# Two relu layers: relu into the rounded part, bias on TensorE, low part from PSUM

## The diff under test

The biases of l1 and f1 come in as a small array of 33 rows (rows 0 and 32 hold the bias, the rest zero). GpSimd rounds it once, and puts the rest that rounding leaves in row 32. For each chunk TensorE adds the bias first, by one matmul of 33 rows against ones, into the bank that the layer's products then add to. ScalarE's relu writes the rounded part directly, and VectorE makes the low part in one operation, max(PSUM, 0) minus the rounded part. TensorE's program also takes l2 and the two halves of f1 in another order.

```diff
+        bias_row = sb("bias_row", [BIAS_ROWS, 2, P], F32R)
+        ones_row = sb("ones_row", [BIAS_ROWS, P], F32R)
...
+            sp.dma_start(bias_raw[:, :, :], t["bias"]).then_inc(ld_bias, 16)      # SyncE
...
+            pool.wait_ge(ld_bias, 16)                                              # GpSimd
+            g.tensor_copy(bias_row[:, :, :], bias_raw[:, :, :]).then_inc(bias_ok, 1)
+            pool.wait_ge(bias_ok, 1)
+            low = BIAS_ROWS - 1
+            g.tensor_tensor(bias_row[low:, :, :], bias_raw[low:, :, :], full(bias_row[low:, :, :]),
+                            ALU.subtract).then_inc(bias_ok, 1)
+            pool.wait_ge(bias_ok, 2)
...
             for c in range(NCH):                                                   # ScalarE
                 act.wait_ge(l1_mm, c + 1)
-                a.activation(bs1[:, cs(c)], ps[:, 4 + c, :], ACT.Relu, bias=vec[:, BL1:BL1 + 1]).then_inc(l1_ok, 1)
+                a.activation(tr[:, 0, cs(c)], ps[:, 4 + c, :], ACT.Relu).then_inc(l1_hi, 1)
...
-                a.activation(bs1[:, cs(c)], ps[:, 4 + c, :], ACT.Relu, bias=vec[:, BF1:BF1 + 1]).then_inc(f1_ok, 1)
+                a.activation(tr[:, 0, cs(c)], ps[:, 4 + c, :], ACT.Relu).then_inc(f1_hi, 1)
...
+            v.tensor_scalar(ones_row[:, :], ones[0:BIAS_ROWS, :], float(P), None, ALU.mult).then_inc(ones_row_ok, 1)
...
+            def relu_low(hi_sem, lo_sem, c):                                       # VectorE
+                dve.wait_ge(hi_sem, c + 1)
+                v.scalar_tensor_tensor(tr[:, 1, cs(c)], ps[:, 4 + c, :], 0.0, full(tr[:, 0, cs(c)]), ALU.max,
+                                       ALU.subtract).then_inc(lo_sem, 1)
             for c in range(NCH):
-                split(l1_ok, l1_hi, l1_lo, bs1, lambda c: parts(tr, c), c)
+                relu_low(l1_hi, l1_lo, c)
             for c in range(NCH):
                 split(l2_ok, l2_hi, l2_lo, bs3, lambda c: parts(lr, c), c)
             for c in range(NCH):
-                split(f1_ok, f1_hi, f1_lo, bs1, lambda c: parts(tr, c), c)
+                relu_low(f1_hi, f1_lo, c)
...
-            for c in range(NCH):                                                   # TensorE
-                wait_split(pe, x2_lo, c)
-                mm3(ps[:, 4 + c, :], pair(w1, 0), parts(xr, c)).then_inc(l1_mm, 1)
-            for c in range(NCH):
+            def bias(c, j):
+                row = ones_row[:, :].rearrange("p (n c) -> p n c", n=1).broadcast_to([BIAS_ROWS, TPC, P])
+                m.matmul(ps[:, 4 + c, :].rearrange("p (n c) -> p n c", c=P), bias_row[:, j, :], row, start=True, stop=False)
+
+            def l2(c):
                 wait_split(pe, l1_lo, c)
                 mm3(ps[:, c, :], pair(w1, 1), parts(tr, c)).then_inc(l2_mm, 1)
-            for c in range(NCH):
-                mm3(ps[:, 4 + c, :], pair(w1, 2), parts(xr, c), stop=False)
+            def f1_of_x(c):
+                bias(c, 1)
+                mm3(ps[:, 4 + c, :], pair(w1, 2), parts(xr, c), start=False, stop=False)
+
+            def f1_of_l2(c):
                 wait_split(pe, l2_lo, c)
                 mm3(ps[:, 4 + c, :], pair(w1, 3), parts(lr, c), start=False).then_inc(f1_mm, 1)
+            for c in range(NCH):
+                pe.wait_ge(x2_ok, c + 1)
+                bias(c, 0)
+                wait_split(pe, x2_lo, c)
+                mm3(ps[:, 4 + c, :], pair(w1, 0), parts(xr, c), start=False).then_inc(l1_mm, 1)
+            l2(0); l2(1); f1_of_x(0); l2(2); f1_of_x(1); l2(3)      # one call a line in the kernel
+            f1_of_l2(0); f1_of_x(2); f1_of_l2(1); f1_of_x(3); f1_of_l2(2); f1_of_l2(3)
```

More of the change, by code:

```diff
@@ L42 @@
 NSMALL = GAIN_COL + 1
+BIAS_ROWS = 33
 def build(nc, t, out):
@@ L151, in build @@
         products = l_f32[0:32, 0, :]
+        bias_raw = l_f32[0:BIAS_ROWS, 0, 0:2 * P].rearrange("p (j c) -> p j c", c=P)
         magnitudes = l_f32[:, 1, :]
@@ L184, in build @@
                              "y2_var", "y2_ln", "y2_rs")]
[L185 to L188, removed]
+        ld_bias, bias_ok, ones_row_ok = [sem(n) for n in ("ld_bias", "bias_ok", "ones_row_ok")]
+        x2_ok, x2_hi, l1_mm, l1_hi, l2_mm, l2_ok, l2_hi = [
+            sem(n) for n in ("x2_ok", "x2_hi", "l1_mm", "l1_hi", "l2_mm", "l2_ok", "l2_hi")]
+        f1_mm, f1_hi, xt_mm, xt_ok, xt_hi, d_mm, d_min, d_exp, d_ln, d_ok, d_ps = [
+            sem(n) for n in ("f1_mm", "f1_hi", "xt_mm", "xt_ok", "xt_hi", "d_mm", "d_min", "d_exp", "d_ln",
                              "d_ok", "d_ps")]
@@ L1143, in _ @@
             pe.wait_ge(w1_lo, 1)
-            for c in range(NCH):
-                wait_split(pe, x2_lo, c)
-                mm3(ps[:, 4 + c, :], pair(w1, 0), parts(xr, c)).then_inc(l1_mm, 1)
-            for c in range(NCH):
+            def bias(c, j):
+                row = ones_row[:, :].rearrange("p (n c) -> p n c", n=1).broadcast_to([BIAS_ROWS, TPC, P])
+                m.matmul(ps[:, 4 + c, :].rearrange("p (n c) -> p n c", c=P), bias_row[:, j, :], row, start=True, stop=False)
+            def l2(c):
                 wait_split(pe, l1_lo, c)
                 mm3(ps[:, c, :], pair(w1, 1), parts(tr, c)).then_inc(l2_mm, 1)
-            for c in range(NCH):
-                mm3(ps[:, 4 + c, :], pair(w1, 2), parts(xr, c), stop=False)
+            def f1_of_x(c):
+                bias(c, 1)
+                mm3(ps[:, 4 + c, :], pair(w1, 2), parts(xr, c), start=False, stop=False)
+            def f1_of_l2(c):
                 wait_split(pe, l2_lo, c)
                 mm3(ps[:, 4 + c, :], pair(w1, 3), parts(lr, c), start=False).then_inc(f1_mm, 1)
+            pe.wait_ge(bias_ok, 2)
+            pe.wait_ge(ones_row_ok, 1)
+            for c in range(NCH):
[3 more added lines that the diff above has]
+                mm3(ps[:, 4 + c, :], pair(w1, 0), parts(xr, c), start=False).then_inc(l1_mm, 1)
+            l2(0)
+            l2(1)
+            f1_of_x(0)
+            l2(2)
+            f1_of_x(1)
+            l2(3)
+            f1_of_l2(0)
+            f1_of_x(2)
+            f1_of_l2(1)
+            f1_of_x(3)
+            f1_of_l2(2)
+            f1_of_l2(3)
             for c in range(NCH):
@@ L1374, in layout @@
     w_ssm[:, 6, 96:96 + NS] = d["L1_attn_W2"]
+    bias = _np.zeros((BIAS_ROWS, 2, P), _np.float32)
+    for r in (0, BIAS_ROWS - 1):
+        bias[r, 0] = d["L1_attn_bl1"].reshape(-1)
+        bias[r, 1] = d["L1_attn_bf1"].reshape(-1)
     state = _np.zeros((96, P), _np.float32)
@@ L1393, in layout @@
         "state": state,
+        "bias": bias,
         "w_mlp": w_mlp,
```

## What the kernel has to compute

```python
lifted = jnp.tanh(jax.nn.relu(x @ Wl1 + bl1) @ Wl2 + bl2)
combined = jnp.concatenate([x, lifted], axis=-1)
x_trans = jax.nn.relu(combined @ Wf1 + bf1) @ Wf2 + bf2
# then, from x_trans: Bm, Cm, delta = softplus(x_trans @ W1 + b1),
# h_new = exp(-celu(delta * A)) * h_prev + x_trans * delta * Bm, output = Cm . h_new
```

## Where the time went without the edit

| | |
|---|---|
| median of 3 runs | 273.7 us |
| the profiled execution's own time | 274.11 us |
| its span in the trace | 272.3 us |
| TensorE (PE) busy | 227.6 us, 84% |
| VectorE (DVE) busy | 223.0 us, 82% |
| ScalarE (ACT) busy | 190.3 us, 70% |
| GpSimd (POOL) busy | 120.1 us, 44% |
| chain that ended last | PE 34%, DVE 32%, ACT 25%, issue 4% |

### One profiled run, no edit

The page is one execution under the profiler, slowest core; times in us unless marked ns, Lnnn a source line. Parts: engine busy times, 40 slices in busy tenths (PEclk is TensorE's granted clock), DMA queues, the critical chain, the costliest instruction groups (busy, mean ns, idle before and its releaser), DMA issues.

```text
span 272.3 us, 2628 instructions
## 1 busy us (share of the span) xinstructions
PE 227.6 (84%) x821; PEld 152.7 (56%) x821; DVE 223.0 (82%) x357; ACT 190.3 (70%) x258; POOL 120.1 (44%) x96
## 2 busy tenths in 40 slices
PE   0857799997999455989996798889999989999970
PEld 0856558634675123344553354457888867888850
DVE  4998696789999899986979695896099999798465
ACT  4499688788767999997998993266954444363330
POOL 3500000000005779599999996067034558155210
PEclk9997599999999755799999999999999999999995
DMA  5940000000000000000000000000000000020002
GB/s 142 392 189 1 4 0 0 0 0 0 2 0 0 0 0 0 1 1 2 0 1 0 0 0 2 2 0 2 0 0 0 0 2 1 0 77 4 0 0 77
DMA packets 4847, 6.16 MB, mean 23 GB/s; under 512 B 384, under 2 KB 2656, under 8 KB 4832
## 3 DMA queue, kind: packets, MB, share of 16 engines
q1 hardware_dynamic: 4832, 5.97, 6.5%
HBM read 4.92 MB, written 1.05 MB: 22 GB/s over the span
## 4 chain that ended last, share of the span: by engine, by line
PE 34%; DVE 32%; ACT 25%; issue 4%; DMA 2%; POOL 1%; SPq 0%; DVEq 0%; ACTq 0%
PE ps L1259 7%; PE ps L1260 7%; PE ps L1195 6%; PE ps L215 3%; PE ps L1171 3%; PE ps L217 2%; PE ps L216 2%; DVE xr L987 2%; DVE bs L972 2%; DVE tr L990 2%; DVE tr L818 2%; ACT bs L587 2%; DMA bx<-in_x_dram 2%; ACT bx L595 2%; ACT bx L587 2%
## 5 line engine op out<-in xcount | busy, mean ns | idle before, releaser
L674 ACT ACTIVATE bs<-ps,vec 128x512 f32<-128x512 f32 x48 | 31.3, 690 | 30.8 <-PE ps L1260 28.4
L380 POOL CAST tr<-bs 96x512 fp32r<-96x512 f32 x4 | 2.4, 608 | 71.0 <-ACT bs L574 70.9
L1171 PE MATMUL ps<-tr,h0sel 96*128 96x512 f32 x64 | 24.1, 501 | 11.5 <-DVE bx L904 5.4
L1171 PEld LDWEIGHTS ps<-tr,h0sel 96*128 96x128 f32 x64 | 12.8, 214 | 25.0 <-DVE bx L904 7.9
L1259 PE MATMUL ps<-xr,wf 128*128 128x512 f32 x64 | 25.4, 396 | 0.0
L1260 PE MATMUL ps<-xr,wf 128*128 128x512 f32 x64 | 25.3, 395 | 0.0
L442 POOL TENSOR_TENSOR xr<-bs,xr 128x512 fp32r<-128x512 f32 x12 | 16.1, 1348 | 18.1 <-DVE xr L987 18.1
L442 POOL TENSOR_TENSOR tr<-bs,tr 128x512 fp32r<-128x512 f32 x8 | 10.9, 1363 | 22.7 <-DVE tr L987 22.7
L987 DVE CAST tr<-bs 128x512 fp32r<-128x512 f32 x16 | 7.4, 488 | 12.6 <-ACT bs L674 12.6
L1195 PE MATMUL ps<-bx,centre 128*128 128x512 f32 x32 | 16.5, 653 | 1.0 <-DVE bx L904 1.0
L442 POOL TENSOR_TENSOR x1r<-bs,x1r 128x512 fp32r<-128x512 f32 x12 | 13.8, 1153 | 8.1 <-DVE x1r L987 8.1
(11 more groups left out here) (232 smaller groups left out, 707.6 us busy)
## 6 DMA issues: line engine op xcount, KB each, us to landing
wf_raw<-in_w_mlp_dram SPq DMA_DIRECT2D x2, 1024.0 KB, 8.7
bx<-in_x_dram SPq DMA_DIRECT2D x4, 256.0 KB, 5.5
out_dram<-bdl SPq DMA_DIRECT2D x4, 256.0 KB, 2.3
wf_raw<-in_w_mlp_dram SPq DMA_DIRECT2D x1, 768.0 KB, 11.0
bdl<-in_w_ssm_dram SPq DMA_DIRECT2D x1, 448.0 KB, 8.2
wa<-in_w_attn_dram SPq DMA_DIRECT2D x1, 256.0 KB, 2.7
w0raw<-in_w_ffn_dram SPq DMA_DIRECT2D x1, 192.0 KB, 7.6
h0T<-in_state_dram SPq DMA_DIRECT2D x1, 48.0 KB, 5.6
```

The source lines that it names most:

```text
L674: a.activation(hbuf[k][:, o, :], ring(mbank(i, stage, k, o)), ACT.Gelu if stage else ACT.Silu, scale=vec[:, s + o:s + o + 1]).then_inc(m_a ...
L1171: last = m.matmul(ps[:, 2 * j + k, :], h0sel[:, group_states(e)[j], :], tr[0:96, 0, cs(2 * (e // NG) + k)], start=True, stop=True)
```

## On the chip

New time over old: 1.0076, so slower.

| | before | after |
|---|---|---|
| median of 23 runs each, taken side by side | 274.28 us | 275.59 us |
| ratio | | 1.0076 (95% interval 1.0054 to 1.0097) |
| profiled execution, its span | 274.11, 272.3 us | 274.97, 273.2 us |
| TensorE busy | 227.6 us | 230.3 us |
| VectorE busy | 223.0 us | 220.4 us |

The change made the kernel slower by 0.76%, about 2.1 us.

The account below looks back on a forecast made before the run. VectorE was taken to bound the kernel where the change acts, with TensorE taking over after it; x_trans splits would end at 81.6 instead of 82.6 us, so 273.7 - 1.0 = 272.7 us, between 271.2 and 274.1.

Parts of the forecast that it names:

- VectorE bounds the layers before, and saves 0.37 us per relu chunk: From l1 splits to first bounded step: VectorE's casts and subtractions fill the chain; eight casts removed gain VectorE alone 3.0 us.
- TensorE takes over as the bound: In the changed layers: TensorE becomes the bound, so only about a third of VectorE's 3.0 us is gained.
- The 40 matmuls from l2 to the end of f1 take 0.23 us each, 9.3 us in all: TensorE, from the first l1 low part at 66.3 us: 40 matmuls take 9.3 us, ending at 75.6.
- The bias matmuls of l1 fall in waits for x2, their input: In l1 on TensorE: the bias matmuls fall in waits for x2; first l1 low part ready 0.70 us after 65.59.
- What follows moves along unchanged: After the x_trans splits: delta, then the state loop, hang on their end and move 1.0 us earlier, otherwise unchanged.
- The strongest way to slower: the stretch of half clock near 100 us gets longer, 275.7 us: TensorE's half clock, about 100 to 115 us, one slice longer: about 3 us more; slower by over 0.5% had chance 0.11.
- The preparation of the bias costs nothing: At the start, on GpSimd and VectorE: preparing the bias is early, small and off the path.

## Review

### Why the prediction was wrong

The change cost 2.1 us (ratio 1.0076) where 1.0 us of gain was forecast, and 275.59 us lies above the range of 271.2 to 274.1. The layers below are the first ones of the third block, l1, l2, f1 and x_trans. The main cause is the bias matmul of 33 rows between matmuls of 128: it costs 0.64 us of TensorE's time, not 0.23, and this makes the changed layers 1.06 us longer than before instead of 1.0 us shorter. The rest is in the state loop, 0.80 us longer in the profiled run, with a stretch of half TensorE clock near 150 us that the profiled run before does not have. A bare delay of the old kernel meets the same; what starts it is open.

**VectorE bounds the layers before, and saves 0.37 us per relu chunk.** Right. The fused operation runs at 0.63 to 0.70 us per chunk where a split took 1.07, and VectorE's busy time between 66 and 83 us fell from 16.49 to 12.77 us.

**TensorE takes over as the bound.** Right: it is busy 17.00 of those 17 us after (16.51 before), and until 77.45 us the chain that ended last holds only its matmuls, where it held VectorE's casts and subtractions before.

**The 40 matmuls from l2 to the end of f1 take 0.23 us each, 9.3 us in all.** This is the step that failed. They took from 65.74 to 76.58 us, 10.84 us. The 36 ordinary ones do run at 0.23; the four bias matmuls cost 0.64 each, 4 x 0.41 = 1.6 us more. A bias matmul's weights are not loaded ahead, nor are those of the product behind it. With the bias padded to 128 rows, and nothing else changed, a bias matmul took 0.23 us and the layers took 22.54 us instead of 24.52, 0.92 below the kernel before, close to the 1.0 us of the forecast. With 33 rows and the ones read plainly instead of repeated through a stride of zero the cost stayed (24.54 us), and so it did with TensorE's old order (24.54 us). The row count is the cause, neither the access pattern nor the order; which counts between 33 and 128 cost the same is not known. The Trainium skill, "TensorE: Matmul & The Clock Gate", section "Why this matters for your kernels", states that a single matmul of 32 rows takes the same time as one of 128. For the matmul by itself the trace agrees, with 33 rows: it is recorded with 0.50 us, and so is the 128-row product behind it, whose weights were not loaded ahead either. What it costs its neighbours is another matter, 0.64 us against 0.23; 32 rows were not run.

**The bias matmuls of l1 fall in waits for x2, their input.** Wrong in part. At 0.64 us each, the four chunks of l1 follow each other every 1.32 us on TensorE, its waits are used up, and the last one starts at 64.93 us, 0.47 us after its operand's last subtraction ended at 64.46. The first l2 matmul therefore starts 1.28 us behind that subtraction, where 0.7 was forecast. The two together, 1.6 + 0.5 = 2.1 us, are the miss of the stretch: 1.06 us longer instead of 1.0 us shorter. The loss of the whole kernel goes with these matmuls: with all eight of them left out the kernel took 272.06 us, ratio 0.9969 (0.9931 to 1.0007), about 1% below the changed one.

**What follows moves along unchanged.** The forecast took the state loop over as it was. Wrong, and this is the rest of the loss. The state loop took 92.47 us before and 93.27 us after. Before, the granted clock stays at 1.0 in the profiled run after 113 us until the last few; after, it is half from about 149.2 to 152.7 us. This needs nothing of the change: the kernel before with one useless VectorE operation of about 1.07 us in these layers took 276.26 us (ratio 1.0106), with the same half clock near 150 us and a loop of 93.54 us. Nor does it take a delay: with the layers 1.02 us shorter, by all but 16 columns of two subtractions left out of the kernel before, half clock came at 146 us and stayed until about 156 us, the loop took 96.16 us, and the gain was gone (ratio 1.0030). The bias padded to 128 rows met the same (loop 96.02 us, ratio 1.0049). The Trainium skill, "TensorE: Matmul & The Clock Gate", section "What's actually happening", says that the throttled clock is the default and that activity releases it. The trace after agrees so far that the clock falls near 150 us when TensorE has been busy about half of the time from 144 to 150 us (3.3 of 6 us). But the profiled run before has the same 3.3 of 6 us and keeps its clock.

**The strongest way to slower: the stretch of half clock near 100 us gets longer, 275.7 us.** The time is near the measured 275.59 us by luck. It named TensorE's clock, but the wrong stretch and no other cost: that stretch was 20.5 us before (92.4 to 112.9 us) and 20.5 after (91.2 to 111.7 us). A second one was added, and the layers became longer, which this way did not foresee.

**The preparation of the bias costs nothing.** Nothing speaks against it. The profiled run after reached the first x2 cast at 57.94 us, and the kernel before with the useless operation, which has none of the preparation, at 57.98 us. The profiled run before reached it at 59.08 us, but two profiled kernels with the changed kernel's own preparation (without the bias matmuls, and in the old order) reached it at 59.23 and 57.84 us, so that distance says nothing of the change.

What stays open: TensorE's load from 144 to 150 us is the same in the profiled run before (1.58 and 1.75 us busy) and after (1.52 and 1.81 us), and only one of the two loses the clock. What decides it was not found. That the longer layers bring it by moving the loop is only argued: in the profiled runs the loop starts at 82.54 us before and at 82.46 us after, and half clock came with longer layers and with shorter ones. The kernel before is known from one profiled run, so how often it meets the late half clock itself is not known, nor how the 2.1 us split between layers and loop over many runs. With 128 rows the layers are shorter, but the kernel was not shown to be faster than with 33: ratio 1.0049 (1.0004 to 1.0095) against 1.0076 (1.0054 to 1.0097).

### What to carry to other kernels

Price a small matmul that is slipped between full ones by the distance from its neighbour ahead to the one behind, not by the pace of the full ones. Here the same number of rows, padded with zeros, brought it down to one ordinary step. TensorE was busy for half of a later stage here, and a microsecond won earlier was lost again there beside half clock. So read the granted clock of later stages, in more than one run, before a small gain is credited. To tell a change's own cost from that of its timing, put the bare delay into the old kernel and time it.

### What the runs showed of the hardware

- A matmul of 33 rows between matmuls of 128, 512 columns each: 0.33 us from the start of the one ahead, 0.43 and 0.34 us to the next two starts, where 0.23 is usual; its weight load starts together with it. With 128 rows each of the four in f1 took 0.23 us, and so did the product behind it.
- Without the bias matmuls, the profiled run had waits of 0.81 and 0.85 us in TensorE's work on l1 and then half clock from 66 to about 69.4 us; the kernel before had waits of 0.73 and 0.82 us there and kept the full clock. In the profiled runs, leaving the bias matmuls out gave longer layers (23.22 us) than keeping them at 128 rows (22.54 us).
- In the eight profiled runs the state loop took 92.47 us without a late half clock, 93.05 to 93.59 us with 3.4 us of it, 94.40 with 6.8 and 96.02 and 96.16 with 10.2.
- The same kernel takes several levels of mean granted clock from run to run: with 128 bias rows 272.45 us at 0.940, 273.90 at 0.934, 276.26 at 0.916.
